# A decoder layer on one core: the batch loop's order of q, k, v, key sum, scores and norms, laid out anew

**Trace summary.** One profiled execution on the slowest core, in us unless ns is written; L12 is line 12 of the kernel. 1 busy time (PEld: TensorE's weight loads), 2 busy tenths in 40 slices (PEclk: granted clock), 3 DMA queues, 4 the chain that ended last, 5 costly groups with the idle time before them and its releaser, 6 DMA issues.

```text
span 363.1 us, 7187 instructions
## 1 busy us (share of the span) xinstructions
PE 299.7 (83%) x2287; PEld 221.6 (61%) x2287; DVE 277.7 (76%) x765; ACT 183.3 (50%) x495; POOL 161.4 (44%) x214
## 2 busy tenths in 40 slices
PE   2497999999999999999998752116899999999993
PEld 1144556666656666666655531113389999999992
DVE  2858799899989999899988734779158877887761
ACT  2114444454545544454545314563077797777960
POOL 3214564457555664457545420000444567555343
PEclk9859999999999999999999955555699999999998
DMA  7998002201111011101100000000116787777522
GB/s 242 271 322 298 0 13 55 54 12 41 52 51 39 12 51 51 51 13 38 51 26 27 28 21 19 0 1 0 52 28 214 197 264 197 228 240 203 133 25 25
DMA packets 23441, 33.09 MB, mean 91 GB/s; under 512 B 2440, under 2 KB 18572, under 8 KB 23308
## 3 DMA queue, kind: packets, MB, share of 16 engines
q1 hardware_dynamic: 20572, 29.08, 26.3%
q0 software_dynamic: 2848, 3.75, 5.9%
HBM read 27.26 MB, written 5.56 MB: 90 GB/s over the span
## 4 chain that ended last, share of the span: by engine, by line
PE 51%; DVE 24%; POOL 8%; issue 7%; ACT 6%; DMA 1%; POOLq 1%; DVEq 0%
POOL rot L437 5%; PE mm L735 4%; PE mm L824 4%; PE sc L810 4%; PE sc L812 4%; PE sc L811 4%; PE mm L825 4%; PE mm L826 4%; DVE phi L1023 3%; PE sc L743 3%; DVE hits L1067 3%; PE mm L748 3%; PE mm L663 3%; ACT ex L534 3%; ACT neg L532 3%
## 5 line engine op out<-in xcount | busy, mean ns | idle before, releaser
L421 POOL TENSOR_SCALAR spread<-mv 112x1 f32<-112x1 f32 x48 | 13.8, 287 | 86.5 <-DVE mv L918 85.4
L477 POOL DMA_INDIRECT out<-yo,idx x16 | 33.2, 2077 | 41.0 <-DVE yo L1158 38.9
L463 POOL DMA_INDIRECT xg<-rows,idx x16 | 19.8, 1240 | 47.3 <-DVE idx L1129 39.2
L824 PE MATMUL mm<-w_hi,h_hi 128*112 128x256 f32 x128 | 36.6, 286 | 0.0
L825 PE MATMUL mm<-w_lo,h_hi 128*112 128x256 f32 x128 | 35.8, 280 | 0.0
L826 PE MATMUL mm<-w_hi,h_lo 128*112 128x256 f32 x128 | 35.8, 279 | 0.0
L1018 DVE TENSOR_TENSOR sm<-sc,tab 112x448 f32<-112x448 f32 x64 | 35.6, 618 | 0.2
L810 PE MATMUL sc<-x_hi,w_hi 128*128 128x224 f32 x128 | 35.1, 274 | 0.5 <-DVE x_lo L1137 0.5
L811 PE MATMUL sc<-x_lo,w_hi 128*128 128x224 f32 x128 | 35.1, 275 | 0.0
L812 PE MATMUL sc<-x_hi,w_lo 128*128 128x224 f32 x128 | 35.1, 274 | 0.0
L423 POOL TENSOR_TENSOR rstd<-spread,tab 112x1 f32<-112x1 f32 x48 | 32.1, 669 | 4.0
(11 more groups left out here) (192 smaller groups left out, 827.5 us busy)
## 6 DMA issues: line engine op xcount, KB each, us to landing
w1s<-w SPq DMA_DIRECT2D x8, 1024.0 KB, 6.6
w2s<-w SPq DMA_DIRECT2D x8, 1024.0 KB, 5.6
cx<-ctx_patches SPq DMA_DIRECT2D x16, 224.0 KB, 2.9
rows<-xr SPq DMA_DIRECT2D x16, 115.5 KB, 1.9
out<-xs SPq DMA_DIRECT2D x16, 112.0 KB, 2.5
xs<-x SPq DMA_DIRECT2D x3, 448.0 KB, 7.9
b2r<-b SPq DMA_DIRECT2D x1, 896.0 KB, 11.6
wqkv<-wqkvT SPq DMA_DIRECT2D x1, 768.0 KB, 4.7
```

Of the source, the lines that this page charges most:

```text
L477: pool.indirect_dma_start(out_rows, bass.IndirectOffsetOnAxis(ap=idx[:, h, e:e + 1], axis=0), yo[:, e % EU, h, :], None, compute_op=ALU.ad ...
L824: pe.matmul(got, h_hi[:, c, t], w2_hi[:, s, c, :], start=(c == 0), stop=False)
```

**Starting point.**

| | us |
|---|---|
| median of 3 runs | 366.52 |
| the profiled execution's own time | 365.38 |
| span of its trace | 363.1 |
| TensorE matmul busy | 299.7 (83%) |
| VectorE busy | 277.7 (76%) |
| ScalarE busy | 183.3 (50%) |
| GpSimd busy | 161.4 (44%) |

**Computes.**

```python
# x (16, 112, 256), ctx (16, 375, 512); H = 16 heads of 16
x = x + attn(layernorm(x));  x = x + cross(layernorm(x), ctx);  x = x + ffn(layernorm(x))

def attn(x):
    q, k = phi(rope(x @ Wq.T)), phi(rope(x @ Wk.T))      # phi(a) = elu(a) + 1
    v = x @ Wv.T
    # at token t, for each head, sums run over s <= t
    den = max(q_t . sum_s k_s, 1e-6)
    y_t = (sum_s (q_t . k_s) v_s) / den
    return y @ Wo.T

def cross(h, ctx, patch_lens):
    out = rmsnorm(h) @ W_in.T + b_in
    s = scan over patches of rmsnorm(ctx)[:, :, :256]    # decayed sum (a matmul here)
    return s[patch of token t] + out

def ffn(x):     # softmax router, each expert takes its top 224 of 1792 tokens
    prob = softmax(x @ Ws + bs).T;  vals, routes = top_k(prob, 224)
    out = (gelu(x[routes] @ W1 + b1) @ W2 + b2) * vals
    return zeros.at[routes].add(out)
```

**Patch.** The turn now computes q, k, v of batch k+2, phi of k+2, the key sum and the divided q of batch k+1, and the scores of batch k. There is one more turn at the start (from -3), and the hardware loop holds 8 turns where it held 12. The first layer norm is done for batch k+3. The first and the third layer norm's normalisation move from VectorE to ScalarE, with a bias that GpSimd computes. On TensorE the 8 score matmuls, the 4 q/k and v matmuls and the 16 value matmuls each stand together; before, other matmuls and transposes stood between them. The buffer of v has four places for two. ScalarE and VectorE get their operations in a new order.

```diff
-SLOT0, FIRST, LAST, SLOT1 = -2, 2, 14, B + 2
+SLOT0, FIRST, LAST, SLOT1 = -3, 2, 10, B + 2
-        vp = sb("vp", [T, 2, H, 2, DH])
+        vp = sb("vp", [T, STEP, H, 2, DH])
...
 # GpSimd
+                if n != 1:
+                    pool.wait_ge(rstd_ready[n], b + 1)
+                    pool.sem_inc(pool_passed, 1)
+                    pool.tensor_scalar(shifted[:, n, j:j + 1], mv[:, n, j, 0:1], rstd[:, n, j:j + 1], -1.0, ALU.mult, ALU.mult).then_inc(shifted_ready[n], 1)
...
+                if has(k + 3):
+                    norm_power(0, k + 3, (j + 3) % STEP, EPS_LN)
...
 # ScalarE
+            def normalise(n, b, r, dst):
+                act.wait_ge(shifted_ready[n], b + 1)
+                act.sem_inc(act_passed, 1)
+                act.activation(dst, xs[:, b, :], ACT.Identity, scale=rstd[:, n, r:r + 1], bias=shifted[:, n, r:r + 1]).then_inc(n_ready[n], 1)
...
 # TensorE, a turn
+                if has(k):
+                    need(pe, qn_ready, k + 1)
+                    need(pe, x2nT_ready, k - 2)
+                    need(pe, dep_ready, k - 1)
+                    flip(tp[1], qn[:, p], KD)
+                    flip(tp[1][:, KD * T:], phi[:, p, D:2 * D], KD).then_inc(tqk_full, 1)
                 if has(k + 1):
+                    need(pe, phi_ready, k + 2)
+                    need(pe, sm_ready, k * 4)
+                    pe.matmul(sc[0][0:T, 0:D], causal, phi[:, (j + 1) % 2, D:2 * D], start=True, stop=True).then_inc(ksum_full, 1)
+                if has(k + 2):
+                    need(pe, n_ready[0], k + 3)
...
+                    flip(tp[0], xn[:, 0, (j + 2) % STEP], KD).then_inc(t1_full, 1)
...
                     need(pe, plug_ready, k)
+                    need(pe, kT_ready, at_most_all(k + 1))
+                    need(pe, x2nT_ready, k - 2)
                     pe.matmul(tp[1][0:T, 0:T], const("depool"), plug[:, (j + 1) % 2, :], start=True, stop=True).then_inc(dep_full, 1)
...
+                if has(k + 2):
...
+                    need(pe, xnT_ready, k + 3)
+                    need(pe, yT_ready, k)
+                    need(pe, rope_done, k + 2)
+                    for c in range(KD):
+                        last = pe.matmul(mm[0][0:T, 0:2 * D], xnT[:, p, c, :], wqkv[:, c, 0:2 * D], start=(c == 0), stop=(c == KD - 1))
+                    last.then_inc(qk_full, 1)
                 if has(k):
...
+                    for c in range(2):
+                        for q in range(4):
+                            own = slice(32 * q, 32 * q + 32)
                             last = pe.matmul(sc[q][0:T, c * 2 * T:(c + 1) * 2 * T], kT[own, p, c, :],
                                              qpad[own, p, c].rearrange("p e t -> p (e t)"), start=True, stop=True)
...
+                if has(k + 2):
+                    need(pe, x2_ready, k - 1)
+                    need(pe, v_ready, (k + 2) * 2)
+                    for c in range(KD):
+                        last = pe.matmul(mm[1][0:T, 0:D], xnT[:, p, c, :], wqkv[:, c, 2 * D:3 * D], start=(c == 0), stop=(c == KD - 1))
+                    last.then_inc(v_full, 1)
+                if has(k - 1):
                     need(pe, x1nT_ready, k)
                     need(pe, x2_ready, k - 1)
-                    need(pe, v_ready, at_most_all(k + 2) * 2)
+                    need(pe, v_ready, at_most_all(k + 3) * 2)
                     for c in range(KD):
-                        pe.matmul(mm[1][0:T, 0:D], x1nT[:, p, c, :], win[:, c, :], start=(c == 0), stop=False)
+                        pe.matmul(mm[1][0:T, 0:D], x1nT[:, (j + 1) % 2, c, :], win[:, c, :], start=(c == 0), stop=False)
...
 # VectorE, a turn
-                if has(k):
-                    dve.wait_ge(ksum_full, k + 1)
-                    dve.tensor_tensor(qk[:], sc[0][0:T, 0:D], phi[:, p, 0:D], ALU.mult).then_inc(qk_ready, 1)
...
+                if has(k + 1):
+                    p = (j + 1) % 2
+                    dve.wait_ge(ksum_full, k + 2)
+                    dve.tensor_tensor(qk[:], sc[0][0:T, 0:D], phi[:, p, 0:D], ALU.mult).then_inc(qk_ready, 1)
...
-                if has(k + 1):
-
-                    p = (j + 1) % 2
-                    dve.wait_ge(ex_ready, k + 2)
-                    dve.scalar_tensor_tensor(phi[:, p], rot[:, p], 1.0, ex[:, p], ALU.add, ALU.max).then_inc(phi_ready, 1)
...
+                if has(k + 2):
+                    p = j % 2
+                    dve.wait_ge(ex_ready, k + 3)
+                    dve.scalar_tensor_tensor(phi[:, p], rot[:, p], 1.0, ex[:, p], ALU.add, ALU.max).then_inc(phi_ready, 1)
```

More of the change, by code:

```diff
@@ L196, in decoder_layer @@
         rstd = sb("rstd", [T, 3, STEP])
+        shifted = sb("shifted", [T, 3, STEP])
         xn = sb("xn", [T, 2, STEP, D])
@@ L299, in decoder_layer @@
         rstd_ready = [sem(f"rstd_ready_{i}") for i in range(3)]
+        shifted_ready = [sem(f"shifted_ready_{i}") for i in range(3)]
         n_ready = [sem(f"n_ready_{i}") for i in range(3)]
@@ L314, in decoder_layer @@
             sem(n) for n in ("rt_full", "logit_read", "lmax_ready", "lexp_ready", "prob_ready"))
-        dve_chain, dve_passed, pool_passed = sem("dve_chain"), sem("dve_passed"), sem("pool_passed")
+        dve_chain, dve_passed, pool_passed, act_passed = sem("dve_chain"), sem("dve_passed"), sem("pool_passed"), sem("act_passed")
         len_ready, len_summed, place_ready, consts_ready, vzero_ready, win_ready, ident_ready, tables_ready = (
@@ L431, in slot @@
                     norm_power(1, k - 1, (j + 3) % STEP, EPS_LN * EPS_RMS / (1 + EPS_RMS))
+                if has(k + 3):
+                    norm_power(0, k + 3, (j + 3) % STEP, EPS_LN)
                 if has(k + 2):
-                    norm_power(0, k + 2, (j + 2) % STEP, EPS_LN)
-                if has(k + 1):
-                    pool.wait_ge(rope_done, k + 2)
-                    pool.tensor_tensor(rot[:, (j + 1) % 2], rot_a[:, (j + 1) % 2], rot_b[:, (j + 1) % 2], ALU.add).then_inc(rot_ready, 1)
+                    pool.wait_ge(rope_done, k + 3)
+                    pool.tensor_tensor(rot[:, j % 2], rot_a[:, j % 2], rot_b[:, j % 2], ALU.add).then_inc(rot_ready, 1)
                 if has(k):
@@ L485, in _ @@
             act.activation(ident_b[:], ident, ACT.Copy).then_inc(ident_ready, 1)
+            def normalise(n, b, r, dst):
+                act.wait_ge(shifted_ready[n], b + 1)
+                act.sem_inc(act_passed, 1)
+                act.activation(dst, xs[:, b, :], ACT.Identity, scale=rstd[:, n, r:r + 1], bias=shifted[:, n, r:r + 1]).then_inc(n_ready[n], 1)
             def slot(k, j):
-                if has(k + 1):
-                    p = (j + 1) % 2
[L490 to L495, removed]
+                p = j % 2
                 if has(k):
-                    p = j % 2
                     act.wait_ge(tqk_full, k + 1)
@@ L503, in slot @@
                     act.activation(kT[:, p].rearrange("p c t -> p (c t)"), tp[1][:, 2 * T:4 * T], ACT.Copy).then_inc(kT_ready, 1)
+                if has(k + 2):
+                    act.wait_ge(t1_full, k + 3)
+                    act.activation(xnT[:, p].rearrange("p k t -> p (k t)"), tp[0][:, 0:KD * T], ACT.Copy).then_inc(xnT_ready, 1)
+                if has(k - 1):
+                    act.wait_ge(dep_full, k)
+                    act.activation(dep[0:T, (j + 1) % 2, :], tp[1][0:T, 0:T], ACT.Copy).then_inc(dep_ready, 1)
                 if has(k):
@@ L507, in slot @@
                     act.activation(is_end[:], tp[0][0:T, 0:T], ACT.Sign).then_inc(ends_read, 1)
[L508 to L516, removed]
+                if has(k - 2):
+                    b, r = k - 2, (j + 2) % STEP
+                    act.wait_ge(st_rows[r], 16 * (b // STEP + 1) if isinstance(b, int) else (b - r + STEP) * (16 // STEP))
+                    normalise(2, b, r, xr[:, r, 0:D])
                 if has(k):
@@ L520, in slot @@
                 if has(k - 1):
-                    p = (j + 1) % 2
                     act.wait_ge(t2_full, k)
-                    act.activation(x1nT[:, p].rearrange("p k t -> p (k t)"), tp[0][:, 0:KD * T], ACT.Copy).then_inc(x1nT_ready, 1)
+                    act.activation(x1nT[:, (j + 1) % 2].rearrange("p k t -> p (k t)"), tp[0][:, 0:KD * T], ACT.Copy).then_inc(x1nT_ready, 1)
                 if has(k - 2):
-                    p = j % 2
                     act.wait_ge(t3_full, k - 1)
                     act.activation(x2nT[:, p].rearrange("p k t -> p (k t)"), tp[1][:, 0:KD * T], ACT.Copy).then_inc(x2nT_ready, 1)
-                if has(k + 1):
-                    p = (j + 1) % 2
-                    act.wait_ge(rot_ready, k + 2)
+                if has(k + 2):
+                    if isinstance(k, int) and k == -2:
+                        act.wait_ge(vzero_ready, 1)
+                    act.wait_ge(v_full, k + 3)
+                    for e in range(2):
+                        act.activation(vp[:, (j + 2) % STEP].rearrange("t (a e) f d -> t a e f d", e=2)[:, :, e, e, :],
```

(137 more changed lines are left out.)

**Predicted.** It took a four-engine circle of waits (11.74 us) as the old bound, TensorE and VectorE together (10.9 us) as the new. 366.5 - 13.5 saved + 3 at the ends gave 356 us, 8 in 10 between 347 and 367.

**Effect.** The kernel now needs 4.7% less time.

The changed kernel takes 349.27 us (median of 4 runs, 347.63 to 349.93) against 366.1 us for the kernel before on the same chip: a ratio of 0.953, with a 95% interval of 0.9485 to 0.9575. That is 16.8 us less. The profiled execution took 347.63 us, its span is 345.8 us.

A forecast was written before the change was run, and what follows sets the result against it.

The forecast's parts named there:

- the mechanism it named first: Steady loop: a circle of waits across four engines, 11.74 us a turn, longer than VectorE's 10.7 us; the change cuts it.
- The change cuts the circle, and the turn falls to what the engines themselves hold.: Steady loop: phi gets about a turn of slack before the key sum; the turn falls from 11.74 to about 10.9 us.
- TensorE's real need is about 10 us.: TensorE, steady loop: recorded busy 11.2 us a turn, but modelled matmul ends overlap, so real need about 10 us.
- VectorE loses 0.82 us, 9.9 us are left, with 0.5 to 1 us of handovers; TensorE and VectorE bound the turn together.: VectorE, steady loop: two 0.41 us normalisations leave; 9.9 us plus handovers remain, about 10.9 us bounded with TensorE.
- One new wait, v's copies before W_in, 0.9 us.: TensorE before W_in, same bank as v: waits for two 0.27 us vp copies and two handovers, 0.9 us.
- The sum: Whole kernel: 16 turns times 0.85 us save 13.5 us, the ends add 3: 366.5 us becomes 356 us.
- The ends: Pipeline's two ends: one more fill turn costs 5 us, lighter last turns give back 2; +3 us.
- The lighter last turns: Last turns of the batch loop: lighter after the change, giving back an estimated 2 us.
- The way to the slower side: TensorE's recorded 11.2 us is real; plus 0.9 us wait, 12.1 us a turn, 375 us; slower by over 0.5%: 0.15.

**Why the prediction was right, and which of its terms were mis-sized.**

The forecast was 356 us in a range of 347 to 367, and faster; measured were 349.27 us. The direction and the mechanism it named first hold, but one half of the cause was missing from it, and three terms of its sum were off.

**The main cause.** Two bounds lay close together in the batch loop, and the change lowered both. The first is a circle of waits (key sum, values, Wo, q and k, rotation, addition on GpSimd, two activations, phi, and the key sum again), 11.74 us a turn. It has a second way of nearly the same length, which the forecast did not name: in 7 of 14 turns of the kernel before, the chain goes from the value matmuls to the residual and the norm statistics on VectorE, and joins the circle again at the rotation or at its addition. Both ways close through phi in the same turn. Of the chain before, a turn of either kind (start us, us, what; key sums at 101.12, 112.86 and 124.48 us):

```profile
103.50 0.87 PE sc L650 x4
...
107.35 0.69 DVE rot_a L998
...
115.09 0.42 DVE xs L943
...
119.14 0.63 DVE rot_a L998
...
124.48 0.68 PE sc L743 x2
```

The second bound is TensorE's own list with its one new wait, measured in the new order: 11.03 us a turn with the score matmuls broken up by the transposes of two norms and 10.29 with all eight in one run. Four kernels bear on it, as ratios to the kernel before:

| | transposes between the scores | scores in one run |
|---|---|---|
| circle as before | 1 (the kernel before) | 0.9994 (0.9951 to 1.0038) |
| circle cut, with the rest of the change | 0.9896 (0.9837 to 0.9955) | 0.953 (0.9485 to 0.9575) |

In the old order the undivided run brings nothing: TensorE's busy time falls from 77.30 to 71.47 us in the same 80 us, and the turn stays at 11.7. That kernel is not a clean test, though. Part of its turns are still held by the circle, but others by a wait that came with it (v is finished later, so W_in waits 1.1 us for ScalarE's copies). With the circle cut and the run still broken, the turn stops at 11.03 us, and the longer pipeline's fill eats most of that. Only the kernel with both has 10.3 us a turn. In the other direction, one added wait in the changed kernel, the second half of the value matmuls waiting for the phi of the same turn, put the turn back to 11.74 us and the kernel to 369.1 us (1.011 of before).

**"The change cuts the circle, and the turn falls to what the engines themselves hold."** Right. In the trace after, a turn's chain is TensorE's matmuls in order, plus one wait.

**"TensorE's real need is about 10 us."** The measured need is 9.75 us, so the figure was close, but it rested on no row, and the step to it missed a part: with the scores broken up the same matmuls need about 0.7 us more. The forecast said nothing of the score run. Put back apart, with the transposes after the sixth of eight, the six and two matmuls took 0.94 and 0.56 us for 0.96 undivided, and the v matmuls behind them 1.06 for 0.88: 13 us of the whole time. With a break after four instead, the halves took 0.58 us each and the kernel 351.9 us. The Trainium skill, in TensorE: Matmul & The Clock Gate, Part 3, says that matmuls on different 32x32 tiles of the array run concurrently; the trace agrees for the 32-row strips of the scores, since two on their own took 0.56 us and four 0.58.

**"VectorE loses 0.82 us, 9.9 us are left, with 0.5 to 1 us of handovers; TensorE and VectorE bound the turn together."** VectorE is left with 9.6 us and is not in the chain of the turn, so its handovers cost nothing that shows there. The norms mattered only a little: put back on VectorE, they cost 3.7 us (353.0 us, 10.75 us a turn). Moved alone in the old kernel they brought about 1% (0.991, 0.9855 to 0.9965), but there the moved first norm came to stand in the chain itself, on ScalarE.

**"One new wait, v's copies before W_in, 0.9 us."** It is there and on the path, with 0.55 us a turn.

**The sum.** The turn came out at 10.3 us where 10.9 were forecast, so the steady gain is 1.45 us in the turn shown, 1.4 against the mean turn before, and not 0.85; from first to last scores the loop lost 25.8 us. The ends were forecast at +3 us, from two estimates that rested on no row, and took 9: the first scores start 6.9 us later (5 forecast), and the stretch from the last scores to the loop's end grew by 2.2 us, where it was to give back 2. The lighter last turns are part of the 25.8 us, so a gain was counted at the wrong place; and about 0.7 us of the longer end is the third norm, which ScalarE starts 2.5 us after the last batch's residual is done, where VectorE started it after 2.1, and which takes 0.6 us there for 0.4. Two errors of opposite sign left 7 us; that the time came within 2% of the forecast is in part luck.

**The way to the slower side**, TensorE's recorded 11.2 us being real work, fell: the same 2287 matmuls are recorded with 9.75 us a turn after, so 1.5 us of the record before was not work that these matmuls need in the new order; about half of it (0.7 us) is what the broken score run costs.

What is not settled: how far the fill could be shortened, and which of the reordered operations outside the circle and the score run add or cost a few tenths of a microsecond a turn; neither was tried. Nor was the undivided run tried in the old order without the later v.

**What to carry to other kernels.**

When two bounds lie close to each other (11.74 and 11.03 us here), undo and redo each part of a change in both orders: a part that measures zero alone (0.9994) can be worth 13 us once the other bound is gone. Before you call it zero, look where the saved time went: here part of it met a wait that the test itself had made. Read an engine's real need from a turn in which the chain is that engine alone, not from its recorded busy time, and look for small matmuls that share the array before putting anything between them. A loop whose longest chain comes back to itself in one turn is helped by a turn of slack, which is paid at both ends of the pipeline (9 us here for 26 gained).

**What the runs showed of the hardware.**

The same scan on VectorE (112 x 112, two inputs in SBUF) takes twice as long where it runs beside GpSimd's multiplication of two tensors. By line, 60 to 140 us, of the kernel before and then of the one after (count, busy us, mean ns, idle before):

```profile
L1033 DVE TENSOR_TENSOR_SCAN ends<-tab,is_end 112x112 f32<-112x112 f32 x7 | 5.6, 796 | 0.0
```
```profile
L1013 DVE TENSOR_TENSOR_SCAN ends<-tab,is_end 112x112 f32<-112x112 f32 x8 | 3.0, 381 | 0.0
```

Before, it starts at 112.92 us, and GpSimd's multiplication runs from 112.74 to 113.46; after, it runs from 108.12 to 108.50, and that multiplication starts only at 109.35; GpSimd's multiplication by one value per partition, which runs beside the scan there from 108.30, leaves it at 0.38 us. The other two kernels in the old order show 0.80 us too, all those in the new order 0.38. The Trainium skill, in the GPSIMD Engine Reference, "1. Specifications", says that GpSimd shares its SBUF interfaces with VectorE and contends with its instructions that have two SBUF inputs; the trace agrees for the multiplication of two tensors. Here it cost nothing that the chain shows: the scan is in no chain of the kernel before.

A normalisation of 112 x 256 takes 0.60 us on ScalarE, with a scale and a bias for each partition, against 0.41 us on VectorE.
